# Second cross attention: keys and queries turned by transposing DMAs instead of by TensorE

## The chip, the cores and the metric

The kernel runs on one core of a Trainium2 chip. The metric is the time of one execution on the device in microseconds (us). A core has TensorE (PE, with its weight loads shown apart as PEld), VectorE (DVE), ScalarE (ACT), GpSimd (POOL) and SyncE (SP, which here only issues DMAs). Every engine runs its own list of instructions in order; semaphores tie them together.

## What is computed

Four layers on x, of 4 batches x 512 rows x 512 columns. The change lies in the third of them, a cross attention with 16 query heads of 32 columns that share 4 key heads:

```python
x = x + tanh(g_xattn[0]) * L0_xattn(layernorm(x), ctx, ...)
x = x + tanh(g_ffn[0])   * L0_ffn(layernorm(x), ...)
x = x + tanh(g_xattn[1]) * L1_xattn(layernorm(x), ctx, ctx, ...)
x = x + tanh(g_ffn[1])   * L1_ffn(layernorm(x), ...)

# L1_xattn(q, k, v, q_norm_w, k_norm_w, w_out)
q, k = rms_norm(q, q_norm_w), rms_norm(k, k_norm_w)
q = q.reshape(B, T, 16, 32).transpose(0, 2, 1, 3)      # k, v: 4 heads of 32
q, k = rope(q), rope(k)
scores = einsum('bgnqd,bgkd->bgnqk', q.reshape(B, 4, 4, T, 32), k) / sqrt(32)
attn = softmax(where(causal, scores, -1e30))
out = einsum('bgnqk,bgkd->bgnqd', attn, v)
return out @ w_out.T
```

## The kernel before, in words

The function `xattn1` computes this layer. Its unit of work is a *group*: one batch and one key head with its four query heads; there are 16 groups, four a batch. Each engine runs the same loop over *passes* (`for u in range(END)`); a group begins every 11 passes (`PER`), a batch every 44 (`SPAN`). In a pass PE makes the scores of one unit (`scores`, tile `c_s`), DVE their row maxima (`maximum`, tile `c_nmax`), and 15 passes later (`LAG`) PE makes the scores of an older unit again, transposed and with the maxima taken off (`shifted`, tile `c_e`), of which ACT takes the exponential (`exponentials`, tile `c_probs`). Then come the weighted values (`weigh`), the row sums (`total`, on bank `c_tr`), the expansion of their inverses (`expand`) and, for the last group of a batch, the output projection (`project`).

Both kinds of scores need keys and queries with the head's columns on the partitions. In fp16 each is kept in parts (high, high again, low), so that a head has `AUG` = 96 columns: `kaug` and `qaug` (named `shared` in the rows, since they lie in an older tile) hold them with the rows of the sequence on the partitions, `kT` and `qaT` hold them turned, on partitions 0 to 95. Partitions 96 to 103 (`AUG` to `FULL`) hold constant pairs in `kT` (a memset by POOL) and the row maxima in `qaT` (written by ACT for each group, `rows_out`). `kaug` and `qaug` are single, `kT` has a slot for even and one for odd batches, `qaT` is single.

While a batch is worked on, the next one is prepared in fixed passes: DVE squares the keys from `kctx` in pass 3 (line 344), splits them into parts in pass 18 (`KEYS_SPLIT`; line 386 on DVE, line 396 on ACT), ACT and DVE write the query parts in passes 20 to 32 (lines 451 and 459). A turn (`turn`, PE, line 1944) is eight transposes of 128 x 96 into a bank, and then one copy of 96 x 1024 out of it by ACT (`turned_out`, line 1840). Two turns do the keys of a batch, eight its queries. They stand in the passes 24, 26 (`KEYS_OUT`) and 35 to 63 (`HEADS_OUT`), counted from the start of the batch before. Five turns of the first batch stand ahead of the passes (`early_out`, lines 1728 and 1835). The bank `c_tr` also serves the row sums and the projection, and whoever takes it waits for its last reader.

ACT and DVE carry a second load: the last layer's weights come in 12 pieces through two stage buffers, first for the sum of their magnitudes (`magnitudes`, line 1871, every six passes from 4), then again to be scaled, clipped and stored as integers (lines 1878, 1775, 1882, every seven passes from 86). SP loads these pieces, the keys and the values in an order written out by hand.

Of the kernel before, what the change touches and what calls it, by code (L numbers as in the profile page):

```python
# [4 lines left out]
P = 128  # L5
# [1457 lines left out]
def xattn1(nc, a, ph, sb, ps, sem, g):  # L1463
# [56 lines left out]

    def turned_to(what, b):
        kind, at = what
        return kT[0:AUG, b % 2, 2 * at:2 * at + 2, :] if kind == "keys" else qaT[0:AUG, 2 * at:2 * at + 2, :]
# [7 lines left out]
    tr_done, tr_read = s("tr_done"), s("tr_read")  # L1531
# [19 lines left out]
    def target(k):  # L1551
        kind, c, h, n = PIECES[k]
        if kind == "gate":
# [3 lines left out]
    KEYS_OUT, HEADS_OUT = (24, 26), (35, 38, 40, 45, 48, 51, 60, 63)  # L1557
    SUM_END = 82
    FILLS = sorted([(SPAN * (b - 1) + at, b, ("keys", k)) for b in range(BATCH) for k, at in enumerate(KEYS_OUT)]
                   + [(SPAN * (b - 1) + at, b, ("heads", k)) for b in range(BATCH) for k, at in enumerate(HEADS_OUT)],  # L1560
                   key=lambda f: f[0])
    TURN_AT = [f[0] for f in FILLS]
    TURNS = [f[1:] for f in FILLS]
    EARLY = sum(at < 0 for at in TURN_AT)

    END = UNITS + LAG + PER + 20
# [12 lines left out]
    def later(k):  # L1579

        return k - EARLY + 1

    def TURNED_FOR(G):

        b, grp = G // KV_HEADS, G % KV_HEADS
        return later(max(k for k, f in enumerate(TURNS) if f[0] == b and f[1] in (("keys", grp // 2), ("heads", 2 * grp + 1))))

    def TURNS_BEFORE(b):

        return later(max(k for k, f in enumerate(TURNS) if f[0] == b - 1))  # L1590

    def KEYS_BEFORE(b):

        k = max(k for k, f in enumerate(TURNS) if f[0] == b - 1 and f[1][0] == "keys")
        return (early_done, k + 1) if k < EARLY else (tr_done, later(k))

    early_ps = [bank[:].bitcast(fp16) for bank in (e_ps[0], e_ps[1], e_ps[2], y_ps, av_ps)]
    EARLY_BY = ("dve", "act", "dve", "act", "dve")
    assert EARLY == len(EARLY_BY)

    with nc.Block() as block:

        @block.sync
        def _(sp):
# [14 lines left out]

            def load_keys(b):  # L1620
                sp.wait_ge(xk_ready, b)
                sp.dma_start(kctx[:], view[:, b]).then_inc(kctx_loaded, 16)
# [5 lines left out]

            sp.dma_start(woT[:], a["w_outT"].rearrange("(c p) n -> p c n", p=P)).then_inc(wo_loaded, 16)
            load_values(1)  # L1630
            load_keys(1)
            for m in range(4):
                load_piece(m)
            load_keys(2)
            for m in range(4, NP - 1):
                load_piece(m)
            load_keys(3)
            load_piece(NP - 1)
            load_piece(NP)
            load_values(2)  # L1640
            for m in range(NP + 1, NP + 6):
                load_piece(m)
            load_values(3)
            for m in range(NP + 6, 2 * NP):
                load_piece(m)
            sp.dma_start(g["gw"][:], a["gate_w"].rearrange("(o n) -> o n", o=1).broadcast_to([P, DIM])).then_inc(g["vec1_loaded"], 16)

        KEYS, KEYS_SCALED, KEYS_TURNED, KEYS_SPLIT = 3, 6, 8, 18
        STATS = 9
        WEIGHT_AT = (16, 20, 26, 28)  # L1650
        HEADS_AT, PARTS_AT = (20, 24, 29, 31), (21, 27, 30, 32)
# [7 lines left out]
        def _(pool):  # L1659
# [26 lines left out]
            for u in range(END):  # L1686
                b = u // SPAN + 1
                if b < BATCH:
                    prepare(b, u % SPAN)
                G, r = group(u - LAG - 7)  # L1690
# [9 lines left out]
        def _(dve):  # L1700
            small = Tally(step)

            def prepare(b, u):
# [10 lines left out]
                if u == KEYS_SPLIT:  # L1714
                    dve.wait_ge(*KEYS_BEFORE(b))
# [115 lines left out]
        def _(act):  # L1831
# [5 lines left out]
            def turned_out(k):  # L1837
                b, what = TURNS[k]
                act.wait_ge(tr_done, later(k))
                nc.scalar.activation(turned_to(what, b), heads_of(tr_ps[:]), ACT.Copy).then_inc(tr_read, 1)  # L1840

# [45 lines left out]
            for u in range(END):  # L1887
# [8 lines left out]
                for k in range(EARLY, len(TURNS)):  # L1896
                    if TURN_AT[k] == u:
# [498 lines left out]
```

## Time and profile before

| | us |
|---|---|
| median of 3 runs | 804.38 |
| lowest and highest run | 804.09, 806.78 |
| profiled execution | 805.56 |
| its span, first to last instruction | 803.8 |
| PE, DVE, ACT, POOL busy | 654.4, 639.3, 616.9, 387.5 |

The profiled execution lasts 805.56 us, of which the span of instructions is 803.8. Busy times are those of an engine over the whole span; matmuls are pipelined, so that a group's busy time can be far below its count times its mean. The second cross attention takes the stretch from about 330 to 650 us.

### The profile page before, as it was taken

To read this page: it belongs to the slowest core of one execution; us is meant where nothing else is said; L and a number is where in the kernel's file an instruction comes from. 1 tells how busy PE (TensorE), PEld (TensorE's weight loads), DVE (VectorE), ACT (ScalarE), POOL (GpSimd) and SP (SyncE) were. 2 spreads that over 40 slices of the span, in tenths; PEclk is the share of its full clock that TensorE was granted. 3 is DMA by queue.
4 is the path that set the end of the run, shared out by engine and by line. 5 is a ranking of instruction groups with operands and counts; after the bars stand their busy time and mean duration, and the time that the engine had idled before them with its cause. 6 is when DMAs were issued, how large, how long until landed. Compare 5 with 4: busy or idle time off the path is not lost. (4 is left out here: it accounts for less than half of the span.)

```text
span 803.8 us, 13366 instructions
## 1 busy us (share of the span) xinstructions
PE 654.4 (81%) x4982; PEld 353.3 (44%) x4982; DVE 639.3 (80%) x979; ACT 616.9 (77%) x845; POOL 387.5 (48%) x494
## 2 busy tenths in 40 slices
PE   8863276777767776678989988798999979999996
PEld 6431133333324332445555555455555534555553
DVE  3689999999999899898687587856645439999994
ACT  3787699899778898378996588649965626988885
POOL 1116516476597668367266136521211415666652
PEclk9986589799879997868999999899999989999999
DMA  8900220000000000432232012112210000001011
GB/s 308 406 13 0 97 61 2 0 1 1 0 1 0 1 1 1 151 121 73 83 113 87 1 38 73 51 37 77 80 40 2 2 37 0 27 28 40 27 41 52
DMA packets 21904, 43.70 MB, mean 54 GB/s; under 512 B 3920, under 2 KB 8528, under 8 KB 21072
## 3 DMA queue, kind: packets, MB, share of 16 engines
q1 hardware_dynamic: 21840, 42.85, 15.3%
q8 instruction: 40, 0.66, 0.3%
q14 instruction: 24, 0.20, 0.1%
HBM read 38.61 MB, written 4.19 MB: 53 GB/s over the span
## 5 line engine op out<-in xcount | busy, mean ns | idle before, releaser
L1740 DVE TENSOR_REDUCE c_nmax<-c_s 128x1 f32<-128x384 f32 (+3 forms) x176 | 108.3, 633 | 71.2 <-PE c_s L1960 70.9
L1861 ACT ACTIVATE c_probs<-c_e 128x512 f32<-128x512 f32 (+1 forms) x176 | 93.2, 558 | 44.2 <-PE c_e L1990 43.4
L1665 POOL TENSOR_TENSOR c_psum<-c_probs 128x1536 f32<-128x1536 f32 x16 | 56.7, 3542 | 132.1 <-ACT c_probs L1861 132.1
L1418 PE MATMUL b_y<-w2q,b_q2T 128*128 128x512 bf16 x256 | 74.3, 445 | 41.6 <-ACT b_q2T L1318 20.5
L1957 PE MATMUL c_s<-c_kT,c_qaT 96*128 96x128 f16 (+3 forms) x256 | 73.4, 320 | 25.9 <-DVE c_nmax L1740 23.4
L2308 PE MATMUL d_gu<-gateq,d_xqT 128*128 128x512 bf16 (+1 forms) x384 | 83.5, 361 | 0.3
L1389 PE MATMUL b_up<-shared,b_xqT 128*128 128x512 bf16 x256 | 72.8, 411 | 2.5 <-ACT hidden L1284 2.5
L1988 PE MATMUL c_e<-c_qaT,c_kT 104*128 104x512 f16 (+3 forms) x256 | 70.7, 310 | 3.0 <-ACT c_qaT L1848 2.3
L1418 PEld LDWEIGHTS b_y<-w2q,b_q2T 128*128 128x128 bf16 x256 | 26.3, 109 | 80.4 <-issue 35.5
L1957 PEld LDWEIGHTS c_s<-c_kT,c_qaT 96*128 96x128 f16 x256 | 25.5, 101 | 72.4 <-DVE c_nmax L1740 50.3
L1960 PE MATMUL c_s<-c_mask,ident_b 128*128 128x128 bf16 x256 | 52.4, 229 | 0.0
L1990 PE MATMUL c_e<-ident_b,c_mask 128*128 128x128 bf16 x256 | 51.2, 225 | 0.0
L2308 PEld LDWEIGHTS d_gu<-gateq,d_xqT 128*128 128x128 bf16 x384 | 35.2, 97 | 35.9 <-issue 6.0
L439 POOL TENSOR_TENSOR c_xsin<-c_xw,ssin 128x256 f32<-128x256 f32 x32 | 31.7, 1011 | 38.3 <-DVE c_xw L420 38.3
L2243 ACT ACTIVATE d_sg<-d_gu,c_xsin 128x512 f32<-128x512 f32 (+1 forms) x48 | 31.2, 651 | 23.9 <-PE d_gu L2308 23.9
L2331 PE MATMUL d_y<-downq,d_q2T 128*128 128x512 bf16 x176 | 40.6, 379 | 4.0 <-ACT d_q2T L2268 4.0
L1848 ACT ACTIVATE c_qaT<-c_e,c_own 8x512 f16<-8x512 f16 x64 | 38.4, 668 | 4.8 <-PE c_e L1970 4.5
L1389 PEld LDWEIGHTS b_up<-shared,b_xqT 128*128 128x128 bf16 x256 | 26.4, 106 | 35.6 <-issue 13.8
L1094 DVE SCALAR_TENSOR_TENSOR b_h<-b_h,b_rstd,b_ln_b 128x2048 f32<-128x2048 f32 x16 | 38.4, 2398 | 2.3 <-POOL b_rstd L1211 2.2
L2147 DVE SCALAR_TENSOR_TENSOR d_h<-d_gu,c_xsin,d_sg 128x512 f32<-128x512 f32 (+1 forms) x48 | 33.6, 700 | 6.5 <-ACT d_sg L2243 6.3
L1086 DVE SCALAR_TENSOR_TENSOR b_h<-hidden,b_nmu,b_ln_g 128x2048 f32<-128x2048 f32 x16 | 37.6, 2348 | 0.0
L1102 DVE TENSOR_REDUCE b_mx<-b_h 128x1 f32<-128x2048 f32 x16 | 36.5, 2284 | 0.4
(246 smaller groups left out, 1822.2 us busy)
## 6 DMA issues: line engine op xcount, KB each, us to landing
c_stage<-in_gateT SPq DMA_DIRECT2D x16, 704.0 KB, 4.0
c_stage<-in_downT SPq DMA_DIRECT2D x6, 768.0 KB, 4.4
xs<-in_x SPq DMA_DIRECT2D x4, 1024.0 KB, 14.3
a_w1f<-in_w1T SPq DMA_DIRECT2D x2, 2048.0 KB, 16.5
hidden<-in_w2T SPq DMA_DIRECT2D x2, 2048.0 KB, 22.3
out<-xs SPq DMA_DIRECT2D x16, 256.0 KB, 2.0
b_ln_g<-in_ln_g SPq DMA_DIRECT2D x1, 1024.0 KB, 4.8
b_ln_b<-in_ln_b SPq DMA_DIRECT2D x1, 1024.0 KB, 7.0
```

The source lines that it names most:

```text
L1094: nc.vector.scalar_tensor_tensor(out=h2[:, n % H2S, :], in0=h2[:, n % H2S, :], scalar=rstd[:, n:n + 1], in1=ln_b[:], op0=ALU.mult, op1=ALU ...
L1389: nc.tensor.matmul(up_ps[k][:, m * DIM:(m + 1) * DIM], xqT[:, n % 4, c, :], w1q[:, c, at:at + DIM], start=(c == 0), stop=False)
L1418: last = nc.tensor.matmul(y_ps[:], q2T[:, n % 2, c, :], w2q[:, c, :], start=(c == 0), stop=(c == IC - 1))
L1665: nc.gpsimd.tensor_tensor(psum[:], region(slot, 0)[:, :, P:], region(slot, 1), ALU.add).then_inc(psum_ready, 1)
L1740: nc.vector.tensor_reduce(nmax[:, G % 2, i, n:n + heads], s_ps[u % 2][:, 0:heads * (i + 1) * P].rearrange("p (n k) -> p n k", n=heads), ax ...
L1861: nc.scalar.activation(probs[:, G % 2, at:at + width], e_ps[fill % 3][:, 0:width], ACT.Exp).then_inc(e_read, 1)
L1957: nc.tensor.matmul(s_ps[u % 2][:, m * width:(m + 1) * width], qaT[0:AUG, grp * GROUP + n + m, i * P:(i + 1) * P], kT[0:AUG, b % 2, grp, 0: ...
L1960: last = nc.tensor.matmul(s_ps[u % 2][:, m * width + i * P:(m + 1) * width], ident_b[:], mask[:], start=False, stop=True)
L1988: nc.tensor.matmul(e_ps[fill % 3][:, m * width:(m + 1) * width], kT[0:FULL, b % 2, grp, k * P:(k + 1) * P], qaT[0:FULL, h + m, k * P:], st ...
L1990: last = nc.tensor.matmul(e_ps[fill % 3][:, m * width:m * width + P], mask[:], ident_b[:], start=False, stop=True)
L2308: last = nc.tensor.matmul(gu_ps[part % 2][:, half, 0:WIDTHS[k]], xqT[:, n % 2, c, :], gateq[:, c, at:at + WIDTHS[k]], start=(c == 0), stop ...
L2331: last = nc.tensor.matmul(y_ps[:], q2T[:, n % 2, c, :], downq[:, c, :], start=(c == 0), stop=(c == NC1 - 1))
```

## The change

Keys and queries are turned by DMAs that transpose from SBUF to SBUF. Only the keys and the first group's queries of the first batch are still turned by PE, in four turns ahead of the passes. All else goes in *moves*: `move_keys(b)` turns a batch's keys, `move_heads(b, grp)` the four query heads of one group. Each move is sixteen calls of `dma_start_transpose`, one per head and 128 rows, all on SP's queue and all counted on one semaphore, `turned`. A call moves 128 columns (`window`): the 96 of the head and 32 more that follow, so partitions 96 to 127 of the turned tile are overwritten too. POOL therefore sets the constants of `kT` again after each key move (`ONES_AT`, pass 29), and ACT's `rows_out` comes after the queries' move as before. The key split goes from pass 18 to pass 20. DVE and ACT wait there, and ACT in front of each of its query parts, for the last move of the batch before. SP's order is now also a loop over passes; SP itself does not wait for passes, only for the semaphores in front of each DMA.

```diff
+    def window(parts, i, h):
+        first = parts[:, i, h, 0:AUG]
+        return bass.AP(first.tensor, first.offset, [first.ap[0], [1, P]])
...
-    KEYS_OUT, HEADS_OUT = (24, 26), (35, 38, 40, 45, 48, 51, 60, 63)
+    KEYS_SPLIT, KEYS_OUT, ONES_AT, HEADS_OUT = 20, 22, 29, (33, 37, 48, 59)
+    TURNS = [(0, ("keys", 0)), (0, ("keys", 1)), (0, ("heads", 0)), (0, ("heads", 1))]
+    MOVE = TILES * GROUP
+    MOVED_AT = {(0, 1): -1, (0, 2): 3, (0, 3): 6}
+    for b in range(1, BATCH):
+        MOVED_AT[b, "keys"] = SPAN * (b - 1) + KEYS_OUT
+        for grp in range(KV_HEADS):
+            MOVED_AT[b, grp] = SPAN * (b - 1) + HEADS_OUT[grp]
+    MOVES = sorted(MOVED_AT, key=lambda move: MOVED_AT[move])
+    MOVED = {move: 16 * MOVE * (k + 1) for k, move in enumerate(MOVES)}
...
+            def move_keys(b):
+                sp.wait_ge(turned, MOVED[b, "keys"] - 16 * MOVE)
+                sp.wait_ge(psetup, 1)
+                if b >= 2:
+                    sp.wait_ge(e_done, exp_of((b - 1) * KV_HEADS - 1, PER - 1))
+                sp.wait_ge(klo_ready, b + 1)
+                sp.wait_ge(khi2_ready, b + 1)
+                for h in range(KV_HEADS):
+                    for i in range(TILES):
+                        sp.dma_start_transpose(kT[:, b % 2, h, i * P:(i + 1) * P], window(kaug, i, h)).then_inc(turned, 16)
+
+            def move_heads(b, grp):
+                if MOVED[b, grp] > 16 * MOVE:
+                    sp.wait_ge(turned, MOVED[b, grp] - 16 * MOVE)
+                if b:
+                    sp.wait_ge(e_done, exp_of((b - 1) * KV_HEADS + grp, PER - 1))
+                sp.wait_ge(qlo_ready, (b + 1) * TILES)
+                for h in range(grp * GROUP, (grp + 1) * GROUP):
+                    for i in range(TILES):
+                        sp.dma_start_transpose(qaT[:, h, i * P:(i + 1) * P], window(qaug, i, h)).then_inc(turned, 16)
...
+            move_heads(0, 1)
+            load_keys(1)
+            load_piece(0)
+            load_piece(1)
+            load_values(1)
             sp.dma_start(woT[:], a["w_outT"].rearrange("(c p) n -> p c n", p=P)).then_inc(wo_loaded, 16)
...
+                if b < BATCH and u % SPAN == ONES_AT:
+                    pool.wait_ge(turned, MOVED[b, "keys"])
+                    pool.wait_ge(q_ready, (b + 1) * TILES)
+                    nc.gpsimd.memset(kT[AUG:FULL, b % 2, :, :].bitcast(fp32), ONE_PAIR).then_inc(psetup, 1)
...
                 if u == KEYS_SPLIT:
-                    dve.wait_ge(*KEYS_BEFORE(b))
+                    dve.wait_ge(turned, MOVED[b - 1, KV_HEADS - 1])
                     prep.key_parts(dve, b)
...
                         if u % SPAN == HEADS_AT[i]:
-                            act.wait_ge(tr_done, TURNS_BEFORE(b))
+                            act.wait_ge(turned, MOVED[b - 1, KV_HEADS - 1])
                             prep.query_heads(act, b, i)
...
-                if r == 0 and TURNED_FOR(G) > 0:
-                    pe.wait_ge(tr_read, TURNED_FOR(G))
+                if r == 0 and G:
+                    pe.wait_ge(turned, MOVED[b, grp])
```

SP at the start of the stage. Before, the projection's weights, the values, the next keys (`kctx`) and the first weight pieces come at once:

```order
L1629 DMA woT<-in_w_outT 128x4x512
L1627 DMA c_values<-in_ctx 128x4x128
L1622 DMA kctx<-in_ctx 128x4x128 [waits c_xk_ready]
L1616 DMA c_stage<-in_gateT 128x1408 x2
L1616 DMA c_stage<-in_gateT 128x1408 [waits c_wabs_ready] x2
L1622 DMA kctx<-in_ctx 128x4x128 [waits c_xk_ready]
```

Now three moves stand among them:

```order
L1633 DMA_TRANSPOSE c_qaT<-shared 128x128 [waits c_qlo_ready]
L1633 DMA_TRANSPOSE c_qaT<-shared 128x128 x15
L1637 DMA kctx<-in_ctx 128x4x128 [waits c_xk_ready]
L1610 DMA c_stage<-in_gateT 128x1408 x2
L1642 DMA c_values<-in_ctx 128x4x128
L1649 DMA woT<-in_w_outT 128x4x512
L1633 DMA_TRANSPOSE c_qaT<-shared 128x128 [waits c_qlo_ready,c_turned]
L1633 DMA_TRANSPOSE c_qaT<-shared 128x128 x15
L1610 DMA c_stage<-in_gateT 128x1408 [waits c_wabs_ready]
L1633 DMA_TRANSPOSE c_qaT<-shared 128x128 [waits c_qlo_ready,c_turned]
L1633 DMA_TRANSPOSE c_qaT<-shared 128x128 x15
```

`kctx` moved behind the first move; the second and the third move each wait for the one before (`c_turned`).

SP later, at the fourth batch's first two groups, in the kernel after the change. Two moves follow each other, and the loads of weight pieces stand behind them:

```order
L1633 DMA_TRANSPOSE c_qaT<-shared 128x128 [waits c_qlo_ready,c_e_done,c_turned]
L1633 DMA_TRANSPOSE c_qaT<-shared 128x128 x15
L1633 DMA_TRANSPOSE c_qaT<-shared 128x128 [waits c_qlo_ready,c_e_done,c_turned]
L1633 DMA_TRANSPOSE c_qaT<-shared 128x128 x15
L1610 DMA c_stage<-in_gateT 128x1408 [waits c_w_ready]
L1612 DMA c_stage<-in_downT 128x3x512 [waits c_w_ready]
```

In before only the piece loads stand here, each waiting for the piece stored before it.

ACT while the third batch is prepared, around its part of the key split (L396). Before, two turns are copied out next to it:

```order
L1861 ACTIVATE c_probs<-c_e 128x512 [waits c_e_done]
L1840 ACTIVATE c_qaT<-c_tr 96x1024 [waits c_tr_done]
L1861 ACTIVATE c_probs<-c_e 128x512 [waits c_e_done] x2
L396 ACTIVATE shared<-c_ksq 128x16x32 [waits c_k_ready,c_tr_done]
L1861 ACTIVATE c_probs<-c_e 128x384 [waits c_e_done]
L1867 ACTIVATE attnT<-c_av 128x512 [waits c_av_done]
L1840 ACTIVATE c_qaT<-c_tr 96x1024 [waits c_tr_done]
L1861 ACTIVATE c_probs<-c_e 128x384 [waits c_e_done]
L451 ACTIVATE shared<-c_turned,c_cq 128x16x2x32 [waits c_cq_ready,c_q_ready,c_tr_done]
```

After:

```order
L1879 ACTIVATE c_probs<-c_e 128x512 [waits c_e_done] x3
L1879 ACTIVATE c_probs<-c_e 128x384 [waits c_e_done]
L1885 ACTIVATE attnT<-c_av 128x512 [waits c_av_done]
L1879 ACTIVATE c_probs<-c_e 128x384 [waits c_e_done]
L396 ACTIVATE shared<-c_ksq 128x16x32 [waits c_k_ready,c_turned]
L451 ACTIVATE shared<-c_turned,c_cq 128x16x2x32 [waits c_cq_ready,c_q_ready,c_turned]
```

The copies (L1840) are gone, the split moved down to the first query parts, and both wait for `c_turned`, the moves' semaphore. On DVE the split (L386) moved in the same way, with the maxima of all later passes behind it.

## Rows read from the trace of the kernel before

**Rows 1.** The page's first part: busy us, share of the span, instructions.

```profile
PE 654.4 (81%) x4982; PEld 353.3 (44%) x4982; DVE 639.3 (80%) x979; ACT 616.9 (77%) x845; POOL 387.5 (48%) x494
```

**Rows 2.** Stretches of 11 passes, one per group, seven of sixteen.

```profile
core 0: us, PE busy (x) PEld busy (x) DVE busy (x) ACT busy (x) POOL busy (x), PEclk, DMA share, GB/s
335.50:347.50 12.00, 7.92 (x58) 4.30 (x57) 11.80 (x29) 5.77 (x7) 2.88 (x5) 0.70 0.69 245
...
378.70:393.10 14.40, 13.76 (x182) 8.47 (x181) 8.39 (x16) 13.35 (x23) 3.44 (x1) 1.00 0.19 59
393.10:408.50 15.40, 14.45 (x190) 9.06 (x189) 13.51 (x31) 13.90 (x23) 6.69 (x7) 1.00 0.31 100
408.50:426.10 17.60, 14.96 (x194) 9.36 (x192) 15.87 (x23) 16.36 (x28) 14.33 (x18) 1.00 0.33 111
...
453.40:468.80 15.40, 14.70 (x195) 9.51 (x194) 9.66 (x23) 12.76 (x21) 3.44 (x1) 1.00 0.00 1
485.00:508.70 23.70, 16.84 (x194) 9.58 (x192) 18.88 (x24) 20.05 (x30) 18.37 (x18) 0.90 0.16 58
...
555.10:570.70 15.60, 14.35 (x189) 8.92 (x187) 9.22 (x17) 15.29 (x23) 3.43 (x1) 1.00 0.21 59
```

**Rows 3.** Waits from 375 to 645: total us, times, longest.

```profile
ACT c_probs L1861 <- PE c_e L1990: 42.6, 43, 4.2
PEld c_s L1957 <- DVE c_nmax L1740: 36.8, 44, 4.3
```

**Rows 4.** Lines from 330 to 645: count, busy us, mean ns, idle before.

```profile
L1840 ACT ACTIVATE c_qaT<-c_tr 96x1024 f16<-96x1024 f16 x29 | 29.6, 1019 | 4.8 <-PE c_tr L1944 4.7
...
L1944 PE MATMUL c_tr<-ident_h,shared 128*96 128x128 f16 x280 | 23.5, 231 | 3.1 <-DVE shared L1757 1.6 <-ACT c_qaT L1840 0.8 <-DVE w_scale L1786 0.6
...
L1840 ACT ACTIVATE c_kT<-c_tr 96x1024 f16<-96x1024 f16 x6 | 6.1, 1014 | 0.5 <-PE c_tr L1944 0.5
```

**Rows 5.** SP's issues (start, us), then DMAs with us to landing.

```profile
1.63 0.42 SPq L618 DMA_DIRECT2D a_bk<-in_b_k  x1
2.10 0.43 SPq L619 DMA_DIRECT2D a_ctxT<-in_ctxT  x1
...
33.65 6.15 SPq L639 DMA_DIRECT2D b1x<-a_b1p  x9
...
c_stage<-in_gateT SPq DMA_DIRECT2D x16, 704.0 KB, 4.0
...
kctx<-in_ctx SPq DMA_DIRECT2D x4, 256.0 KB, 6.0
...
a_bk<-in_b_k SPq DMA_DIRECT2D x1, 0.5 KB, 2.1
```

**Rows 6.** Timeline of the stage's start, SP, DVE and ACT.

```profile
329.83 0.37 SPq L1629 DMA_DIRECT2D woT<-in_w_outT  x1
...
337.89 0.68 DVE L344 TENSOR_TENSOR c_ksq<-kctx 128x512 f32<-128x512 f32 x1
...
358.83 1.16 ACT L451 ACTIVATE shared<-c_turned,c_cq 128x1024 f16<-128x1024 f32 x1
```

**Rows 7.** Timeline: a batch's last query parts (L459), later rows that wait.

```profile
378.02 0.75 DVE L459 SCALAR_TENSOR_TENSOR shared<-c_turned,c_cq,shared 128x512 f16<-128x512 f32 x1 [0.77 <-ACT shared L451]
...
420.84 1.16 ACT L451 ACTIVATE shared<-c_turned,c_cq 128x1024 f16<-128x1024 f32 x1
...
452.73 0.75 DVE L459 SCALAR_TENSOR_TENSOR shared<-c_turned,c_cq,shared 128x512 f16<-128x512 f32 x1
...
502.13 1.15 ACT L451 ACTIVATE shared<-c_turned,c_cq 128x1024 f16<-128x1024 f32 x1
...
538.76 0.75 DVE L459 SCALAR_TENSOR_TENSOR shared<-c_turned,c_cq,shared 128x512 f16<-128x512 f32 x1 [1.32 <-ACT shared L451]
...
561.91 1.47 ACT L1878 ACTIVATE c_stage<-c_stage,c_winv 128x1408 f32<-128x1408 f32 x1
...
613.23 0.23 PE L1957 MATMUL c_s<-c_kT,c_qaT 96*128 96x128 f16 x1
```

## What the change will do to the time, predicted before it ran

> **What bounds the kernel now.** I read the page first. Its first part [rows 1] shows three engines with about the same load (PE 81%, DVE 80%, ACT 77% of 803.8 us), so the share of the whole says nothing; the stage that the change touches has to be looked at by itself. The second cross attention begins at 329.8 us [rows 6] and its last group's first scores start at 613.23 us [rows 7]. Cut into groups of 11 passes [rows 2], an ordinary group takes 14 to 18 us. Where no next batch is prepared (the stretch from 378.7, that from 453.4) PE is 95% busy (13.76 of 14.40 us) and ACT 83 to 93%. Where the next batch's queries are prepared on DVE (393.1 and 408.5) DVE stands at 88 to 90% and PE at 94 and 85%. In the stretch from 555.1 ACT is at 98% (15.29 of 15.60). So PE, ACT and DVE limit it in turn, with a few tenths of a microsecond of slack per pass. The waits [rows 3] say the same: PE's weight loads lost 36.8 us to DVE's maxima, ACT lost 42.6 us to PE. SP and the DMA engines have nothing pressing to do there.
>
> **What it removes.** In before, 35 turns run inside the passes: 280 transposes on PE, and 35 ACT copies out of the bank [rows 4]. On PE they cover 23.5 us and 3.1 us of waiting precede them, so 26.6 us, 0.76 us a turn. On ACT they are 29.6 + 6.1 = 35.7 us, 1.02 us a turn. Since PE and ACT are near their limit together, a turn gives back what the slower one saves, about 0.76 us, where DVE does not hold the pass, and I take half of that, 0.38, where DVE is at 80% or more: the first two groups and those from 393.1, 408.5, 468.8 and 485.0 (four of the six are in [rows 2], at 80 to 98%). By the turn positions in the table of the old code (8 a batch in heads, 2 in keys), 20 turns lie in groups of the first kind and 15 in groups of the second: 20 x 0.76 + 15 x 0.38 = 20.9 us. Bounds: 15 us if DVE gives nothing back, 36 us if ACT is the limit everywhere. Of the five turns ahead of the passes one goes, from the end of a chain in which ACT's copy ends as late; I count it at nothing.
>
> **What it adds.** 18 moves of 16 transposing DMAs, 288 in all, on SP's queue. Each move waits until the one before it has landed. The trace of before has no transposing DMA, so the price is bounded from both sides. Below: SP issues a plain DMA over 128 partitions in 0.42 to 0.43 us [rows 5], 0.47 from start to start. Above: if each is finished before the next begins, it costs what the smallest DMAs take to land, 2.1 us [rows 5]. The nearest row is that of the only DMAs in this trace that go from SBUF to SBUF: nine of them kept SP for 6.15 us, 0.68 us each [rows 5]. I take 0.68. A move then lasts D = 16 x 0.68 + 2.1 = 13.0 us. (At 0.47 it is 9.6 us, at 2.1 it is 35.7.)
>
> What 13 us does at each place where someone waits:
>
> *Start.* SP issues the first move at 329.8 and is free at 340.7; only then come the next batch's keys (kctx), which DVE used at 337.89 [rows 6]. Issue takes 0.4 us and landing I set at 3.0 (bounds 2.1 and the 6.0 that kctx has [rows 5]): 344.1, so DVE stands 6.2 us late in pass 3, and PE behind it through the scores' banks. The second move starts when the first has landed and five loads are issued (343.1), lands at 356.1; the third goes from 356.6 to 369.6. DVE and ACT now wait in pass 20 for this third move before they overwrite kaug and qaug. ACT's copy of that pass stood at 358.83 [rows 6]; 6.2 later is 365.0. Another 4.6 us. Sum 10.8.
>
> *Second batch to third.* The moves of a batch's four groups can start when its last query parts are written, at 378.02 + 0.75 = 378.8, and the fourth must have landed before the next batch's split in pass 64, where ACT's row starts at 420.84 [rows 7]. That leaves 42.1 us, less 4.2 that the eight turns in between give back: 37.9. Four moves need 52.0. DVE and ACT stand for 14.1 us, with all maxima and exponentials queued behind them.
>
> *Third to fourth.* From 453.5 to 502.13 [rows 7] is 48.6, less 4.2: 44.4 against 52.0, so 7.6 us.
>
> *Fourth batch.* Two moves follow each other on SP, with a weight piece behind them: 539.5 + 13.0 + 10.9 of issue + 0.5 + 4.0 of landing for the piece [rows 5] = 567.9. ACT scales that piece at 561.91 [rows 7], less 3.0 for four turns: 558.9. ACT, the limit there, waits 9.0 us.
>
> The other joints hold. A key move starts after the split in pass 20 and the queries of its batch are ready in pass 32; twelve passes are 16 to 19 us at the pace of [rows 2], more than 13. The new memset on POOL waits for the key move in pass 29 and PE needs it 30 passes later. The first scores of a batch come some 12 to 13 us after its last query parts, so within 2 us of their move, and the chains above contain that.
>
> Sum: 10.8 + 14.1 + 7.6 + 9.0 = 41.5 lost, 20.9 won, net 20.6 slower. The profiled execution lasted 805.56 us (span 803.8 and 1.8 around it), so 826.2; it stood 1.2 above the median of 804.38, so I predict **825 us**.
>
> **The rivals.**
>
> *All hidden (faster).* If a transposing DMA costs SP no more than a plain one, D is 9.6. The start then loses 2.8 us (kctx lands at 340.7; the third move lands at 359.4, ahead of 358.83 + 2.8), the first chain 38.4 against 37.9, so 0.5, the second nothing, the piece 561.1 against 558.9, so 2.2. 5.5 lost and 20.9 won: 15.4 faster, **789 us**. For it speaks the even 0.42 to 0.43 us of SP's rows, whatever is moved; against it the 0.68 of the SBUF ones. Between the two prices the result runs on a straight line from -15.4 to +20.6, and crosses zero at 0.56 us per DMA. The Trainium skill ("Advanced Engine Details and Errata", section "X-Bar Transpose (TRN2)") holds that transposing DMAs are as fast as regular ones, which would be this rival. No row of before bears on it.
>
> *One at a time (much slower).* If the sixteen do not overlap, SP's chain sets the stage. At 1.0 us each, D is 18.1: the start loses 26.1 (kctx at 349.2, third move at 384.9 against 358.8), the chains 34.5 and 28.0, the piece 19.2, together 107.8, so **891 us**. At 2.1 us each 18 moves last 643 us, the last lands at 973, and from the scores that need it (613.23) to the end were 190.6 more: 1165. For it speaks only that nothing in the trace excludes it. The Trainium skill ("VectorE: DVE Perf Modes", section "The three transpose paths") gives 1309 ns for a 128x128 transpose by DMA against 390 ns on TensorE and so speaks against the change. By that figure a move would be an estimated 23.0 us and 18 of them 415, and the kernel some 937 us. Against it, the waits around TensorE's transposes and the ACT copy are what is really saved here, and rows 4 price these directly.
>
> *No change.* The two sums cancel at prices near 0.56 us.
>
> **How the numbers follow.** Chances: forecast 0.48, hidden 0.30, cancelled 0.06, one at a time 0.16. Around 0.68 the result climbs by some 170 us per microsecond of price, so the forecast's own range, prices 0.58 to 0.90, is 808 to 863. The range over the cases goes from 787 (the hidden rival's time with 2 us of a better gain) to 892 (the edge of the serial rival), which leaves out that rival's higher times, 0.16, and a little below. Within 0.3%, 2.4 us, is about what a measurement of this kernel tells from no change. Faster 0.30, same 0.06, slower 0.64.
>
> **What would show it.** The rows of SP: the start-to-start time of the sixteen DMAs (0.68 forecast), and the time from the first issue to the wait's end (13.0). DVE's key split in pass 20 of the first three batches should be preceded by idle time of 4 to 14 us that ends with a DMA, and the squares of kctx near 344 instead of 337.89. PE's transposes in the passes and ACT's 35 copies should be gone, and an undisturbed group (the fourth, the eighth) should be about 2 us shorter. If SP's spacing is under 0.55 and the key split has no wait, the prediction is wrong in its price; if the groups without a wait are not shorter, in its gain. PE's granted clock was 0.90 in the stretch from 485.0, where it was 71% busy, against 1.00 in the full ones [rows 2]; long stalls may cost more by that than I counted.

## Result and the profile after

The changed kernel takes 971.09 us (median of four, 968.75 to 973.31) against 804.74 for the kernel before on the same chip (804.09 to 806.78): ratio 1.206, 95% interval 1.2025 to 1.2098. It is a fifth slower, far above the forecast of 825 and above the range's end of 892. The profiled execution took 973.31 us, its span 971.4.

First the page's first part, to be held against [rows 1].

```profile
PE 660.0 (68%) x4694; PEld 349.3 (36%) x4694; DVE 641.2 (66%) x978; ACT 588.7 (61%) x810; POOL 383.6 (39%) x497
```

The change did what it says: 288 matmuls and 35 ACT instructions fewer. DVE (641.2 us against 639.3), ACT and POOL are busy for about as long as before or less, and the span is 168 us longer, so what was added is waiting. PE's busy time even grew with fewer instructions, which the granted clock of the next view explains.

The same groups of 11 passes as in [rows 2], in the changed kernel; the columns are those given there.

```profile
335.90:363.60 27.70, 7.20 (x34) 2.39 (x33) 11.98 (x29) 2.94 (x4) 2.87 (x5) 0.52 0.42 131
...
445.20:468.10 22.90, 15.54 (x165) 9.49 (x164) 13.41 (x31) 9.30 (x16) 9.38 (x15) 0.80 0.22 53
468.10:517.40 49.30, 17.67 (x179) 10.46 (x176) 14.31 (x23) 16.85 (x29) 11.55 (x9) 0.64 0.33 95
...
545.30:569.60 24.30, 13.56 (x168) 8.12 (x166) 9.75 (x23) 10.07 (x17) 3.44 (x1) 0.85 0.11 23
...
591.70:645.20 53.50, 17.92 (x178) 10.92 (x176) 18.96 (x25) 18.44 (x28) 15.06 (x9) 0.63 0.25 66
698.50:732.80 34.30, 16.25 (x167) 9.61 (x166) 9.40 (x17) 13.72 (x20) 3.44 (x1) 0.69 0.26 68
```

Groups that took 12.0, 15.4, 17.6, 15.4, 23.7 and 15.6 us take 27.7, 22.9, 49.3, 24.3, 53.5 and 34.3. No engine is near its limit in any of them; in the worst two PE works 36 and 33% of the time. The granted clock fell with it, to 0.52 to 0.64 where PE stands most, against 0.90 to 1.00 in [rows 2] from the fourth group on (1.00 is the level of 2.4 GHz; 0.52 is a stretch spent nearly all at 1.2 GHz, with PE mostly idle in it). Single instructions take longer at the lower clock (the matmuls into `c_s` 357 ns on average, 320 before), and PE's busy sum rose by that. What the clock adds to the time of the whole was not measured by itself.

What is busy is SP's queue. Its timeline in the stage, from the first move on (start us, us from first to last issue, what, count):

```profile
330.44 20.31 SPq L1633 DMA_TRANSPOSE c_qaT<-shared  x16
350.80 0.58 SPq L1637 DMA_DIRECT2D kctx<-in_ctx  x1
...
353.63 21.64 SPq L1633 DMA_TRANSPOSE c_qaT<-shared  x16
...
376.43 20.22 SPq L1633 DMA_TRANSPOSE c_qaT<-shared  x16
...
399.07 21.20 SPq L1623 DMA_TRANSPOSE c_kT<-shared  x16
...
421.48 21.53 SPq L1633 DMA_TRANSPOSE c_qaT<-shared  x16
...
742.57 22.34 SPq L1633 DMA_TRANSPOSE c_qaT<-shared  x16
```

Of the 17 distances from the start of one move to the start of the next, 13 are 22.1 to 23.2 us. The others are 23.6, 25.2, 30.0 and 38.6; in the two longest SP stands before the next batch's query parts or a stage buffer. Over the stage the rows of the eighteen moves add up to 383 us, between the first at 330.44 and the end of the last at 764.91: SP is inside a move 88% of that time. Five moves a batch at 22.6 us are 113 us. A batch of four groups took 58 to 86 us before and takes 109 to 129 now (445.2 - 335.9 is the first). So SP's queue sets the stage's pace. One transposing DMA holds SP for a median of 1232 ns, 1274 ns from start to start, and that from the first move on; in most moves one or two take longer, up to 2.5 us. It lands 2.3 us after its issue began, in the page's part on DMA issues (count, us to landing):

```profile
c_qaT<-shared SPq DMA_TRANSPOSE x240, 2.3
```

So the sixteen do overlap in flight. It is the issue, and not the transfer, that comes one at a time.

Where the others stand, from the waits between 330 and 787 us (total us, times, longest):

```profile
DVE shared L386 <- DMA c_qaT<-shared: 83.0, 3, 30.8
ACT shared L396 <- DMA c_qaT<-shared: 57.2, 3, 26.6
...
PE c_s L1968 <- DMA c_qaT<-shared: 47.3, 8, 10.4
ACT gateq L1889 <- DMA c_stage<-in_gateT: 35.7, 5, 20.7
ACT c_stage L1896 <- DMA c_stage<-in_gateT: 31.6, 2, 18.5
...
DVE c_ksq L344 <- DMA kctx<-in_ctx: 15.5, 1, 15.5
...
ACT downq L1889 <- DMA c_stage<-in_downT: 13.0, 1, 13.0
POOL c_kT L1711 <- DMA c_kT<-shared: 11.1, 2, 5.8
```

The key split (L386 on DVE, L396 on ACT) waits in all three batches for the last group's move. The scores of eight groups wait up to 10 us for their own move. The magnitudes (L1889) and the scaling (L1896) of the weight pieces wait for loads that stand behind moves on SP. The squares of kctx, at 337.89 before [rows 6], come at 353.98, and the first split is held 25 us on DVE:

```profile
353.98 0.69 DVE L344 TENSOR_TENSOR c_ksq<-kctx 128x512 f32<-128x512 f32 x1 [15.50 <-DMA kctx<-in_ctx]
...
397.77 0.43 DVE L386 CAST shared<-c_ksq 128x512 f16<-128x512 f32 x1 [25.28 <-DMA c_qaT<-shared]
```

### The profile page after: what moved, and what is told of

Same layout as the page of the kernel before. It is cut to its first block and busy times, and to the rows that moved or that the text cites. A ratio compares the mean times of both kernels' runs of the same rounds, so it can differ in the third digit from the quotient of the medians.

```text
span 971.4 us, 13034 instructions
## 1 busy us (share of the span) xinstructions
PE 660.0 (68%) x4694; PEld 349.3 (36%) x4694; DVE 641.2 (66%) x978; ACT 588.7 (61%) x810; POOL 383.6 (39%) x497
## 2 busy tenths in 40 slices
DMA packets 67984, 53.16 MB, mean 55 GB/s; under 512 B 50000, under 2 KB 54608, under 8 KB 67152
## 3 DMA queue, kind: packets, MB, share of 16 engines
q1 hardware_dynamic: 67920, 52.32, 17.6%
## 5 line engine op out<-in xcount | busy, mean ns | idle before, releaser
L1968 PE MATMUL c_s<-c_kT,c_qaT 96*128 96x128 f16 (+3 forms) x256 | 83.0, 357 | 171.5 <-DVE c_nmax L1763 104.5
L1968 PEld LDWEIGHTS c_s<-c_kT,c_qaT 96*128 96x128 f16 x256 | 28.4, 112 | 226.5 <-DVE c_nmax L1763 154.4
L1418 PE MATMUL b_y<-w2q,b_q2T 128*128 128x512 bf16 x256 | 73.6, 441 | 45.0 <-DVE b_q2T L1122 22.1
L2001 PE MATMUL c_e<-c_qaT,c_kT 104*128 104x512 f16 (+3 forms) x256 | 78.9, 342 | 18.3 <-ACT c_probs L1879 16.5
L1389 PE MATMUL b_up<-shared,b_xqT 128*128 128x512 bf16 x256 | 70.3, 400 | 2.7 <-ACT hidden L1284 2.7
L1971 PE MATMUL c_s<-c_mask,ident_b 128*128 128x128 bf16 x256 | 60.0, 256 | 0.0
L386 DVE CAST shared<-c_ksq 128x512 f16<-128x512 f32 x4 | 1.7, 425 | 83.0 <-DMA c_qaT<-shared 83.0
L2003 PE MATMUL c_e<-ident_b,c_mask 128*128 128x128 bf16 x256 | 56.2, 243 | 0.0
L2253 ACT ACTIVATE d_sg<-d_gu,c_xsin 128x512 f32<-128x512 f32 (+1 forms) x48 | 31.3, 652 | 23.9 <-PE d_gu L2318 23.8
L2001 PEld LDWEIGHTS c_e<-c_qaT,c_kT 104*128 104x128 f16 x256 | 28.5, 111 | 38.4 <-ACT c_probs L1879 15.2
## 6 DMA issues: line engine op xcount, KB each, us to landing
hidden<-in_w2T SPq DMA_DIRECT2D x2, 2048.0 KB, 22.6
```

Source lines behind the costliest of these rows:

```text
L1389: nc.tensor.matmul(up_ps[k][:, m * DIM:(m + 1) * DIM], xqT[:, n % 4, c, :], w1q[:, c, at:at + DIM], start=(c == 0), stop=False)
L1418: last = nc.tensor.matmul(y_ps[:], q2T[:, n % 2, c, :], w2q[:, c, :], start=(c == 0), stop=(c == IC - 1))
L1968: nc.tensor.matmul(s_ps[u % 2][:, m * width:(m + 1) * width], qaT[0:AUG, grp * GROUP + n + m, i * P:(i + 1) * P], kT[0:AUG, b % 2, grp, 0: ...
L1971: last = nc.tensor.matmul(s_ps[u % 2][:, m * width + i * P:(m + 1) * width], ident_b[:], mask[:], start=False, stop=True)
L2001: nc.tensor.matmul(e_ps[fill % 3][:, m * width:(m + 1) * width], kT[0:FULL, b % 2, grp, k * P:(k + 1) * P], qaT[0:FULL, h + m, k * P:], st ...
L2003: last = nc.tensor.matmul(e_ps[fill % 3][:, m * width:m * width + P], mask[:], ident_b[:], start=False, stop=True)
```

## Experiments

| what runs | us, median (lowest to highest) | ratio to before, 95% interval |
|---|---|---|
| changed kernel | 971.09 (968.75 to 973.31) | 1.2025 to 1.2098 |
| sixteen plain DMAs a move | 837.81 (835.80 to 838.12) | 1.0371 to 1.0409 |
| eight transposing DMAs a move | 836.23 (835.49 to 837.28) | 1.0370 to 1.0407 |
| four plain | 799.82 (795.48 to 804.60) | 0.9898 to 0.9959 |
| four transposing | 799.80 (797.28 to 803.39) | 0.9884 to 0.9943 |
| sixteen transposing, loads first | 969.16 (967.88 to 970.81) | 1.2018 to 1.2062 |
| four plain, split in pass 18 | 801.97 (800.59 to 804.20) | 0.9951 to 0.9978 |
| no moves after the second batch's keys | 793.87 (793.17 to 794.90) | 0.9838 to 0.9876 |
| the same, split in pass 18 | 799.43 (797.22 to 800.19) | 0.9897 to 0.9937 |
| through device memory, first order | 810.69 (806.92 to 813.02) | 1.0041 to 1.0082 |
| through device memory, pieces first | 802.07 (800.75 to 805.20) | 0.9952 to 0.9981 |

The changed kernel, the one with loads first and the two by way of device memory do the whole computation. Those with plain DMAs move keys and queries without turning them, those with eight or four transposing DMAs turn shifted columns for some heads, and the two without moves leave most of them out: they show times, and are no kernels to use.

**The price of one transposing DMA, by itself.** In the kernel before, SP issues, in a stage where it has time, three rounds of six shapes, then four plain SBUF-to-SBUF copies:

```diff
+ for rows, cols in ((16, 128), (32, 128), (64, 128), (128, 128), (128, 256), (128, 512)):
+     sp.dma_start_transpose(out, src16[0:rows, 0:cols]).then_inc(probed, 16)
+ for k in range(4):
+     sp.dma_start(scratch[:, k * P:(k + 1) * P], src16[:, k * P:(k + 1) * P]).then_inc(probed, 16)
```

> The kernel before, with 18 transposing DMAs and 4 plain ones from SBUF to SBUF put on SP's queue in the first feed-forward layer, where SP has nothing to do: three rounds of 16, 32, 64 and 128 rows by 128 columns, then 128 rows by 256 and by 512 columns, on data that nobody uses. Time as before (805). The question is what SP's issue costs by shape. Theory A, SP works on each tile of 16 rows by 128 columns: from 0.43 us for a plain DMA and 1.23 for eight tiles, 0.1 us a tile, so 0.53, 0.63, 0.83, 1.23, 2.03 and 3.64 us. Theory B, a transposing DMA has a fixed price: about 1.2 us for all six shapes. Theory C, what SP waits for is the transfer and not its own work: a DMA alone after a pause issues in about 0.5 us and only later ones are slow.

SP's timeline of this run (the first row includes two waits between the rounds):

```profile
105.52 25.10 SPq L1074 DMA_TRANSPOSE vctx<-qw  x18
132.06 2.44 SPq L1079 DMA_DIRECT2D vctx<-qw  x4
```

The issue of one took, in the third round, 1113, 1226, 1228, 1233, 1247 and 1267 ns for the six shapes in order. A transpose of 128 by 512, 32 times the data of 16 by 128, holds the queue 14% longer, and 1113 is also the first of its round. The plain copies took 0.60 us each (503 ns for the first). So the price is per instruction, as theory B has it. This kernel took 802.68 us, in a single run.

**The same moves at a lower price.** Sixteen plain copies in place of sixteen transposes (`dma_start` for `dma_start_transpose` in both moves).

> The changed kernel with each of the 288 transposing DMAs replaced by a plain one of the same 128x128 window to the same place; keys and queries are not turned, so the scores are of other numbers. All waits and all places on SP's queue stay. Theory of the price: at 0.47 us an issue and 2.1 us to land a move is 9.6 us, 5.5 us are lost in the joints and 20.9 won, 789 us. Rival, the waits and the order on SP cost by themselves: over 805 us.

Eight transposes of 128 by 256 a move, windows two heads wide (both loops over heads then go in steps of two):

```diff
-    return bass.AP(first.tensor, first.offset, [first.ap[0], [1, P]])
+    return bass.AP(first.tensor, first.offset, [first.ap[0], [1, 2 * P]])
-    MOVE = TILES * GROUP
+    MOVE = TILES * GROUP // 2
```

> Eight transposing DMAs of 128 rows by 256 columns per move in place of sixteen of 128 by 128 (the second head of each pair lands shifted, so the scores are not the reference's). Theory (only the time for which SP's queue is held counts, a fixed 1.25 us per transposing instruction): a move holds the queue 10.1 us, as sixteen plain transfers did at 0.645 us (10.3 us), so the time is that kernel's, 830 to 845 us. Rival (the transposing itself adds something beyond its issue, by bytes or by a shared path): above 850. Rival (the loss is linear in the instructions between 4 and 16): 799.8 plus a third of 171, 857.

837.81 and 836.23 us. The expectation of 789 for the sixteen plain ones missed: from start to start they took 0.64 us and not 0.47, so a move was 12 us and not 9.6. The time is in its rival's range, but not for its reason: further down the same waits and the same order take 799.82. The one kernel moves by sixteen instructions of 0.64 us, the other by eight of 1.29 us, and a move lasts about 12 us in both: in this timeline of the eight, the second starts 11.84 us after the first.

```profile
387.56 10.71 SPq L1633 DMA_TRANSPOSE c_qaT<-shared  x8
398.31 0.58 SPq L1610 DMA_DIRECT2D c_stage<-in_gateT  x1
399.40 10.80 SPq L1633 DMA_TRANSPOSE c_qaT<-shared  x8
```

The waits agree too, place by place (sixteen plain first, 330 to 660 us, then eight transposing):

```profile
DVE shared L386 <- DMA c_qaT<-shared: 20.3, 3, 8.0
...
ACT gateq L1889 <- DMA c_stage<-in_gateT: 13.5, 3, 10.7
...
ACT c_stage L1896 <- DMA c_stage<-in_gateT: 7.3, 1, 7.3
...
DVE c_ksq L344 <- DMA kctx<-in_ctx: 5.5, 1, 5.5
```

```profile
DVE shared L386 <- DMA c_qaT<-shared: 21.1, 3, 8.0
...
ACT gateq L1889 <- DMA c_stage<-in_gateT: 12.8, 3, 10.8
...
ACT c_stage L1896 <- DMA c_stage<-in_gateT: 7.0, 1, 7.0
...
DVE c_ksq L344 <- DMA kctx<-in_ctx: 5.5, 1, 5.5
```

At 12 us a move the two kinds cannot be told apart: what counts is the time for which a move holds SP's queue, and turning the data on its way costs nothing more that can be seen. With four instructions a move, plain (one per tile for a group's four heads) and transposing (128 by 512):

> The changed kernel with four plain DMAs per move in place of sixteen transposing ones (four heads in one DMA); keys and queries are not turned. A move is 4 x 0.47 + 2.1 = 4.0 us and is late nowhere, so this shows what the removed turns are worth by themselves. By the prediction's term 20.9 us: 784 us; by its bounds 769 to 790. Rival, PE and ACT give nothing back since DVE holds the passes: 800 to 805.

> The changed kernel with four transposing DMAs of 128x512 per move in place of sixteen of 128x128: the same count of 16-row tiles, a quarter of the instructions. They read 512 columns in a row instead of four windows 96 apart, so that three of four heads get shifted columns. Theory A (SP works per tile): 4 x 3.7 + 1.1 = 15.9 us a move against 21.5, and by the sum that rises 171 us per microsecond of price (0.92 instead of 1.28 for 128x128) some 900 us. Theory B (fixed price per instruction): 4 x 1.3 + 1.1 = 6.3 us a move, nothing late, 785 us.

Both take 799.8 us, 0.7 and 0.9% faster than before. A quarter of the transposing instructions, for as many blocks of 128 by 128, turns +20.6% into -0.9%. Neither bytes nor packets explain it: the four wide ones move 53.11 MB in 61070 packets over the whole kernel, the sixteen 53.16 MB in 67984. But both missed their expectations of 784 and 785, so the gain of taking the turns off PE was smaller than I had it. Two runs below follow that.

**Is it the queue as a whole, or a sum of separate waits?** The five loads of the stage's start go ahead of the first move:

```diff
-            move_heads(0, 1)
             load_keys(1)
...
             sp.dma_start(woT[:], ...)
+            move_heads(0, 1)
```

> The changed kernel with the five loads of the stage's start (keys' input, two pieces, values, output weights) ahead of the first move instead of behind it; all else as changed. Theory (SP's queue is the bound of the whole stage: 18 moves of 20 to 22 us issued back to back, so an order inside it only moves the waits about): 963 to 976 us. Rival (the prediction's sum of separate waits, of which the late keys' input is one): the 15.5 us that VectorE waits for it and some of the 13 to 35 us for pieces come back, 930 to 958.

969.16 against 971.09. The wait for kctx and its 15.5 us are gone, and 12.5 us of those for the pieces' magnitudes. In their place later moves are waited for longer (330 to 787 us):

```profile
DVE shared L386 <- DMA c_qaT<-shared: 90.6, 3, 33.7
...
PE c_s L1968 <- DMA c_qaT<-shared: 56.5, 8, 10.3
...
ACT gateq L1889 <- DMA c_stage<-in_gateT: 23.2, 5, 18.8
```

The first is 7.6 us longer than in the changed kernel, the second 9.2. With a full queue this order inside it only moved the waits about.

**What is the gain without moves?** From the kernel of four plain DMAs all moves are dropped, with the waits for them, but those of the first batch and the second batch's keys.

```diff
                         if part == "keys":
-                            move_keys(b)
-                        else:
+                            if b == 1:
+                                move_keys(b)
+                        elif b == 0:
                             move_heads(b, part)
```

> The kernel of four plain transfers a move, with the moves of the first batch and the keys of the second alone; from then on nothing is turned or moved at all, and the scores use what lies there (their values are left out; the rows are still made). So it shows what taking the turns off TensorE and ScalarE is worth with no move to pay for. Theory (the gain itself was over-sized, since VectorE and ScalarE bound several groups): 793 to 799 us, groups 8 to 13 as long as with the four plain transfers. Rival (the prediction's 20.9 us of gain is there, and even short moves eat two thirds of it): 782 to 788.

> The same with the key split in pass 18, as in the kernel before, instead of pass 20. Theory (the later split costs nothing by itself): within 3 us of pass 20. Rival (the earlier split, free of any move, gives back the longer groups 5 and 13): 4 to 8 us less than with pass 20.

793.87 us with the key split in pass 20, 799.43 in pass 18: 11.9 and 6.3 us less than before. My expectation that the split's place costs nothing failed. Two passes later is worth 5.6 us here, and by this count only the rest, 6.3 us, belongs to the turns (net of what the short moves of the first batch cost). The traces of the two show where some of the 5.6 lie. In each of the three batches the group that holds the split is 0.8 to 0.9 us longer with pass 18. Another 1.6 us lie in a group without one, where the granted clock was 0.91 and not 1.00, as the last of these rows (pass 18) and the last of those further down (pass 20) show:

```profile
404.70:422.30 17.60, 14.27 (x179) 8.39 (x176) 15.83 (x22) 14.75 (x25) 14.33 (x18) 1.00 0.40 126
560.60:579.10 18.50, 14.47 (x166) 8.25 (x165) 13.09 (x17) 13.35 (x20) 3.43 (x1) 0.91 0.25 79
```

In the run with four plain DMAs a move, pass 18 had also been no better:

> As the kernel with four plain transfers a move (keys and queries moved but not turned), with one number set back: the key split starts in pass 18 of a batch, as in the kernel before, and not in pass 20. Theory (the later key split meets VectorE's work on the query weights and eats part of the gain of removing TensorE's turns): 793 to 797 us against 799.8 with pass 20, with the gaps of 4 to 5 us at VectorE in groups 5, 9 and 13 back to 2 to 3. Rival (the removal of the turns is worth no more than that, since VectorE bounds these groups anyhow): 799 to 801, the same group lengths.

It gave 801.97 against 799.82, so the theory that the later split had eaten the gain fell. The pair says little more: with pass 20 five of the ten times lie at 795.5 to 797.5 us and five at 802.2 to 804.6, with pass 18 all eight at 800.6 to 804.2. Why pass 20 is better was not followed up.

Where the gain is lost is seen in the groups of the run without moves, pass 20 (columns as in [rows 2]):

```profile
377.70:390.60 12.90, 12.36 (x157) 7.00 (x157) 8.39 (x17) 10.71 (x19) 3.43 (x1) 1.00 0.24 73
390.60:404.90 14.30, 13.08 (x167) 7.59 (x166) 13.35 (x32) 11.40 (x20) 6.75 (x7) 1.00 0.41 126
404.90:421.60 16.70, 14.38 (x178) 8.27 (x176) 14.97 (x23) 14.93 (x26) 14.16 (x18) 1.00 0.37 113
449.40:463.00 13.60, 13.29 (x170) 8.00 (x169) 9.63 (x22) 10.06 (x17) 3.44 (x1) 1.00 0.01 2
...
543.70:557.90 14.20, 12.93 (x167) 7.65 (x165) 9.17 (x18) 13.21 (x20) 3.44 (x1) 1.00 0.25 73
557.90:574.80 16.90, 12.88 (x166) 7.61 (x165) 12.89 (x18) 13.18 (x20) 3.42 (x1) 1.00 0.25 82
```

Three groups that the prediction counted in full lost 1.5, 1.8 and 1.4 us (14.4 to 12.9, 15.4 to 13.6, 15.6 to 14.2) and held three turns each: 0.5 to 0.6 us a turn, not 0.76. PE is still 91 to 98% busy in them. Two groups with DVE near its limit lost 1.1 and 0.9. The last row is a group that became longer, 15.4 to 16.9 us. In before it was:

```profile
570.70:586.10 15.40, 14.06 (x183) 8.61 (x181) 10.07 (x18) 15.03 (x22) 4.24 (x1) 1.00 0.28 96
```

Its DVE column grew from 10.07 to 12.89 with 18 instructions in both, and the timelines show which: a clip on DVE beside a sum on POOL, in the kernel before and then without moves.

```profile
572.16 4.24 POOL L1665 TENSOR_TENSOR c_psum<-c_probs 128x1536 f32<-128x1536 f32 x1 [12.96 <-ACT c_probs L1861]
...
572.21 0.90 DVE L1775 TENSOR_SCALAR c_stage<-c_stage 128x1536 f32<-128x1536 f32 x1
```

```profile
558.86 3.42 POOL L1682 TENSOR_TENSOR c_psum<-c_probs 128x1536 f32<-128x1536 f32 x1 [10.90 <-ACT c_probs L1878]
...
559.36 3.75 DVE L1797 TENSOR_SCALAR c_stage<-c_stage 128x1536 f32<-128x1536 f32 x1
```

Before, the two started within 0.05 us of each other, the clip took 0.90 us and POOL's sum 4.24. After, POOL was half a microsecond ahead; its sum took 3.42, and the clip stood until it was over, 3.75 us. With the turns gone the two met in another order, and 2.85 us of DVE went into it.

Added up over the windows of all groups in both traces, the 15 turns that the prediction counted at half gave 5.4 us where it had 5.7. The 20 that it counted in full gave 6.1 where it had 15.2. Two of those groups gave nothing: the one just shown, and the one from 426.1 to 453.4, which takes 27.9 us instead of 27.3, with a granted clock of 0.94 instead of 1.00.

**A version that turns everything with four instructions a move.** The rows of a batch go to device memory with one plain DMA for the keys and one for the queries; then each head's 512 by 128 block is turned from there:

```diff
+ sp.dma_start(q_dram[b].rearrange("(t p) c -> p t c", p=P), rows_of(qaug, QW)).then_inc(stored, 16)
...
- for i in range(TILES):
-     sp.dma_start_transpose(qaT[:, h, i * P:(i + 1) * P], window(qaug, i, h)).then_inc(turned, 16)
+ sp.dma_start_transpose(qaT[:, h, :], q_dram[b][:, h * AUG:h * AUG + P]).then_inc(turned, 16)
...
- dve.wait_ge(turned, MOVED[b - 1, KV_HEADS - 1])
+ dve.wait_ge(stored, 16 * (2 * b - 1))
```

So the key split and the query parts, on ACT too, now wait for the store alone and no longer for the last move: the moves read the copy in device memory.

> The whole computation, with the rows of keys and queries first stored to device memory by one plain DMA per batch and kind, then turned by four transposing DMAs of 512 rows by 128 columns per move (one per head) from there; keys' input ahead of the first move, key split back in pass 18. Theory (a fixed 1.25 us of SP's queue for each transposing instruction, whatever its size): a move holds the queue 5.1 us and is down 7.5 us after its start, the time is 790 to 800 us, under both kernels. Rival (the price goes with the 128-row blocks in an instruction when it reads device memory): 4 x 4 x 1.23 = 20 us a move, 940 to 980. Rival (the round trip through device memory lands late and first scores wait some 3 us per batch more): 805 to 820.

810.69 us, slower than before by 0.6% and in the range of the last rival. The price per instruction held (an undisturbed move of four takes 5.03 to 5.11 us). The way through device memory is 6.2 us to landing for the queries and 5.7 for the keys, ahead of each first move, but the scores waited only 3.0 us in all for their moves. More was lost by ACT, whose magnitudes waited for pieces that stood on SP behind moves (330 to 650 us):

```profile
ACT gateq L1900 <- DMA c_stage<-in_gateT: 17.8, 4, 11.6
```

So pieces were put ahead of moves, and the split went back to pass 20:

```diff
-    KEYS_SPLIT, KEYS_OUT, ONES_AT, HEADS_OUT = 18, 20, 29, (33, 37, 48, 59)
+    KEYS_SPLIT, KEYS_OUT, ONES_AT, HEADS_OUT = 20, 22, 29, (33, 38, 48, 59)
...
-            move_heads(0, 1)
             load_piece(0)
             load_piece(1)
+            move_heads(0, 1)
```

> The whole computation, by way of device memory as in the run before it (four transposing DMAs of 512 rows by 128 columns a move), with weight pieces no longer queued behind moves: the first two pieces ahead of the first move, the second move of a batch one pass later so that a piece goes ahead of it, and the key split in pass 20. Theory (the 10.9 us that it stood above the four wide transposes came mostly from ScalarE waiting for pieces stuck on SP behind moves, 17.8 us of waits against 6.0, and less from the longer way): 799 to 806 us. Rival (the store of the queries, 6.2 us until it is down, ahead of every first move is what costs): 808 to 812, unchanged.

```profile
ACT gateq L1900 <- DMA c_stage<-in_gateT: 8.1, 3, 4.4
```

802.07 us, ratio 0.9967 (0.9952 to 0.9981): 0.3% faster than before and 169 us faster than the changed kernel, with the whole computation done. Three numbers and the order changed at once, so the 8.6 us are not split between the pieces and the key split.

## Why the prediction was wrong, by its steps

**The price of a transposing DMA is the step that failed.** I took 0.68 us from the nearest row, the plain SBUF copies [rows 5]; it is 1.27 us from start to start. The plain copies were priced about right (0.60 to 0.64 measured). The mistake was to take a plain copy for near to a transposing one. D was 22.6 us, not 13.0. The bounds, 0.47 to 2.1, held it, but the range stopped at a price near 1.0.

**The losses at a given D** were built on the right places, and fit better in sum than one by one. Their sum rose from 41.5 at D = 13.0 to 107.8 at 18.1, 13 us for each microsecond of D, so 166 at 22.6; with the gain as predicted that gives 805.6 + 166 - 20.9 - 1.2 = 950. Of the miss of 146 us the price alone makes 125 by this line. That the sum comes so near is partly luck: at 22.6 its terms put 23.8 + 52.5 + 46.0 = 122.3 us on the three splits, where DVE waited 83.0, and nothing on the first scores, which waited 47.3.

At D = 12, where the runs with sixteen plain and eight transposing DMAs lie, the terms are 28.5 us. There kctx cost 5.5 (the sum has 5.2), the three splits 20 to 21 (2.6 + 10.1 + 3.6 = 16.3) and the scaling of a piece 7.0 to 7.3 (7.0). These are close. Left out were the pieces' magnitudes on ACT, 12.8 to 13.5 us, which the same queue holds up; with them the places come to 46 or 47 us, and the two runs stand 42 and 44 us above the one without later moves.

**The gain** was over-sized: 20.9 us with bounds of 15 to 36, measured 6.3 without the later split and 11.9 with it, both under the lower bound. The term that failed is the 20 turns at 0.76 us: in the three groups shown a turn gave 0.5 to 0.6, and in two others nothing, in one of them where DVE and POOL met. The moved split, worth 5.6 us, I had not priced at all.

**"The other joints hold"** was true near 12 us, where PE's first scores waited 0.6 us in all with eight transposing DMAs, and not at 22.6. There the first scores of eight groups waited 47.3 us, and POOL's memset 11.1.

**The signs I named.** SP's spacing was 1.27 instead of 0.68, the time from the first issue to the next move mostly 22 to 23 instead of 13.0. DVE's split had a wait in pass 20 of all three batches, of 25 to 31 us instead of 4 to 14. PE's transposes and ACT's copies were gone. The fourth and eighth groups were 1.4 to 1.8 us shorter in the runs with moves of 12 us or less, where about 2 was forecast; in the changed kernel they took longer, the eighth 24.3 us.

**The rivals.** The "all hidden" one is out: transposing DMAs are not as cheap as plain ones here. The Trainium skill ("Advanced Engine Details and Errata", section "X-Bar Transpose (TRN2)") has them as fast as regular DMAs, and this trace disagrees for the small ones: 1.23 us of issue against 0.60 for a plain copy of the same block. Nor would a plain copy's price have given its 789: with sixteen plain ones the time is 837.81. The even 0.42 to 0.43 us that I had for it was a choice of rows; single loads held SP for 0.34 to 0.65 us in the trace of before, and a few for longer. "One at a time" came true in its size: on the straight line between its 891 at 1.0 and 1165 at 2.1, a price of 1.27 stands at 958. Of its reason one half held, SP's chain sets the stage; the other did not, since the DMAs overlap in flight and only their issue is serial. The figure of the Trainium skill ("VectorE: DVE Perf Modes", section "The three transpose paths"), 1309 ns for a 128x128 transpose by DMA, agrees with the 1232 to 1274 ns for which one holds SP's queue, while it landed only 2.3 us after its start; the estimate from it, 937 us, would have been 34 us short instead of 146. I weighed it at 0.16 because the price of PE's turns was known from rows; but that price says nothing of the one in doubt.

**What stays open:** why the split two passes later gains 5.6 us, why the times with four plain DMAs lie at two levels, and how the 8.6 us of the last version divide. Whether a second queue could share the issue was not tried.

## What to carry to other kernels

Many small DMAs cost by their number: count the instructions, multiply by the issue time of that kind on its queue, and compare with the time between the moment the data is ready and the moment it is needed. A queue that is full for the whole stage can't be helped by an order inside it, but by fewer and larger instructions. When the kind of transfer is not in the trace, a plain one is at best a lower bound (0.60 against 1.23 us here): let the range reach to the worst price that can't be excluded, and look at what a queue sums to at that price.

## What the runs showed of the hardware

- A transposing DMA held SP's queue 1.11 to 1.27 us for anything from 16x128 to 128x512, from SBUF; 512x128 from device memory took 1.26 (5.03 to 5.11 us for four). A plain SBUF-to-SBUF copy of 128x128 held it 0.60 us, a load from device memory 0.42 to 0.43 [rows 5], or 0.58 in the row of kctx above. Single issues in the stage took up to 2.5 us.
- The landing was 2.2 to 2.7 us after the start of the issue for those shapes from SBUF (one 3.1), and from device memory a median of 3.7 us for the queries and 2.8 for the keys.
- A clip on DVE that started 0.5 us after a sum on POOL stood until that sum was over: 3.75 us instead of 0.90. Where the two started within 0.05 us of each other POOL gave way, 4.24 instead of 3.42. The Trainium skill ("SBUF — State Buffer", section "Terms") says that the two share a pair of ports, held by one of them for a whole instruction while the other is blocked; these rows agree.
- TensorE's granted clock was 0.52 to 0.64, between its levels of 1.2 and 2.4 GHz, in groups where PE was busy 26 to 36% of the time, against 1.00 in full ones [rows 2].
